# Expert choice on Trainium2: a threshold search with three bits a step, counted on TensorE, and a new order of lists and logits

## What was changed

The search sets three bits a step: 7 candidates in 10 steps instead of 3 in 15. The sum within a partition on DVE is gone; DVE writes the comparisons as bf16 in two halves of 8 tiles, and PE sums them by 16 matmuls with ones, 8 as soon as a half is there. The count of the scores above the threshold is also made by 16 matmuls. One piece of expert 0 stands between two counts instead of one or two; the other pieces stand before the first list and between lists 0 to 3. Lists 4 to 6 move behind the first turns (transposes of gathered tokens) of the sparse experts. In both routed layers the logits of a chunk are computed between the transposes of the layer norm ahead of them, instead of all 16 tiles after the last transpose.

```diff
@@ layer_norm, tensor
             last.then_inc(trd, 1)
+            if c > 0:
+                s.after_chunk(pe, c - 1)
+        s.after_chunk(pe, NCH - 1)
@@ softmax_routing
-    def tensor(pe):
-        wait_loaded(pe)
-        for t in range(NT):
-            if t % 4 == 0:
-                xT_ready(pe, t // 4)
+    def chunk_logits(pe, c):
+        if c == 0:
+            wait_loaded(pe)
+        xT_ready(pe, c)
+        for t in range(4 * c, 4 * c + 4):
             last = nc.tensor.matmul(bank[:, t * E:(t + 1) * E], xT[:, 128 * t:128 * t + 128], wr[:, :],
                                     start=True, stop=True)
-        last.then_inc(logits, 1)
+        if c == NCH - 1:
+            last.then_inc(logits, 1)
@@ chosen_experts
-    CANDS = 3
-    STEPS = 15
+    CANDS = 7
+    STEPS = 10
@@ tensor
-        for n in range(STEPS + 1):
-            pe.wait_ge(partd, n + 1)
-            nc.tensor.matmul(cnt, ones[:, :], part[:, :], start=True, stop=True).then_inc(cntd, 1)
-            dense(2 - n % 2 if n < STEPS else 0)
+        for n in range(STEPS):
+            for half in range(2):
+                pe.wait_ge(partd, 2 * n + half + 1)
+                for t in range(8 * half, 8 * half + 8):
+                    last = nc.tensor.matmul(cnt, k.ones16[:, :], at_least[:, :, t, :], start=(t == 0), stop=(t == NT - 1))
+            last.then_inc(cntd, 1)
+            dense(1)
+        pe.wait_ge(partd, 2 * STEPS + 1)
+        for t in range(NT):
+            last = nc.tensor.matmul(cnt[:, 0:E], k.ones16[:, :], gt[:, t, :], start=(t == 0), stop=(t == NT - 1))
+        last.then_inc(cntd, 1)
...
-        for e in range(SPARSE):
+        dense(4)
+        for e in range(4):
             listing(e)
-            dense(2)
-        dense(PIECES)
+            dense(5 if e < 2 else PIECES)
         turn(0)
-        for e in range(SPARSE):
+        listing(4)
+        up_step(0)
+        turn(1)
+        listing(5)
+        up_step(1)
+        listing(6)
+        turn(2)
+        down_step(0)
+        for e in range(2, SPARSE):
             up_step(e)
             if e + 1 < SPARSE:
                 turn(e + 1)
-            if e > 0:
-                down_step(e - 1)
+            down_step(e - 1)
         down_step(SPARSE - 1)
@@ vector
-            link(nc.vector.tensor_tensor(ge3[:, :, :, :], G[:, :, :].unsqueeze(1).broadcast_to(by_cand),
-                                         cand[:, :, :].unsqueeze(2).broadcast_to(by_cand), ALU.is_ge))
-            nc.vector.reduce_sum(part[:, :].rearrange("p (c e) -> p c e", e=E),
-                                 ge3[:, :, :, :].rearrange("p c t e -> p c e t"), AX.X).then_inc(partd, 1)
+            for half in range(2):
+                ts = slice(8 * half, 8 * half + 8)
+                nc.vector.tensor_tensor(at_least[:, :, ts, :], G[:, ts, :].unsqueeze(1).broadcast_to(by_cand),
+                                        cand[:, :, :].unsqueeze(2).broadcast_to(by_cand), ALU.is_ge).then_inc(partd, 1)
...
-        link(nc.vector.tensor_tensor(eq[:, :, :], G[:, :, :], bc(thr), ALU.is_equal))
-        dve.sem_inc(flagd, 1)
-        link(nc.vector.tensor_tensor(gt[:, :, :], G[:, :, :], bc(thr), ALU.is_gt))
-        nc.vector.reduce_sum(part[:, 0:E], gt[:, :, :].rearrange("p t e -> p e t"), AX.X).then_inc(partd, 1)
+        nc.vector.tensor_tensor(gt[:, :, :], G[:, :, :], bc(thr), ALU.is_gt).then_inc(partd, 1)
+        nc.vector.tensor_tensor(eq[:, :, :], G[:, :, :], bc(thr), ALU.is_equal).then_inc(flagd, 1)
...
-        for e in range(SPARSE):
+        for e in range(4):
             if e > 0:
                 one_hot(e)
             take_list(e)
...
-        for q in range(NCH):
-            add_dense(q)
-        x_lower(0)
-        for q in range(NCH, CHUNKS):
-            add_dense(q)
-        for e in range(SPARSE):
+        x_lower(0)
+        one_hot(4)
+        take_list(4)
+        lower(0, 0)
+        lower(0, 1)
+        x_lower(1)
+        one_hot(5)
+        take_list(5)
+        lower(0, 2)
+        lower(0, 3)
+        one_hot(6)
+        take_list(6)
+        for q in range(CHUNKS):
+            add_dense(q)
+        for e in range(1, SPARSE):
             lower(e, 0)
             lower(e, 1)
             if e + 1 < SPARSE:
                 x_lower(e + 1)
             for f in range(2, FB):
                 lower(e, f)
-            if e > 0:
-                weigh(e - 1)
+            weigh(e - 1)
         weigh(SPARSE - 1)
```

More of the change, by code:

```diff
@@ L151, in layer_norm @@
     s.x_ready, s.xT_ready = x_ready, xT_ready
+    s.after_chunk = lambda pe, c: None
     def vector(dve):
@@ L727, in sync @@
             sp.dma_start(br[:, :], br_d.partition_broadcast(128)).then_inc(loaded, 16)
-    def tensor(pe):
-        wait_loaded(pe)
-        for t in range(NT):
-            if t % 4 == 0:
-                xT_ready(pe, t // 4)
+    def chunk_logits(pe, c):
[3 more added lines that the diff above has]
+        for t in range(4 * c, 4 * c + 4):
             last = nc.tensor.matmul(bank[:, t * E:(t + 1) * E], xT[:, 128 * t:128 * t + 128], wr[:, :],
                                     start=True, stop=True)
-        last.then_inc(logits, 1)
+        if c == NCH - 1:
+            last.then_inc(logits, 1)
+    s.chunk_logits = chunk_logits
     def vector(dve):
@@ L757, in scalar @@
         nc.scalar.activation(ez[:, :, :], z[:, :, :], ACT.Exp).then_inc(ezd, 1)
-    s.sync, s.tensor, s.vector, s.scalar = sync, tensor, vector, scalar
+    s.sync, s.vector, s.scalar = sync, vector, scalar
     return s
@@ L795, in chosen_experts @@
     keep = sb(name + "_keep", [128, 2, CANDS + 1, E], FP32)
-    part = sb(name + "_part", [128, CANDS * E], FP32)
     need = sb(name + "_need", [128, E], FP32)
@@ L805, in chosen_experts @@
     gated = sb(name + "_gated", [128, DENSE, NT], FP32)
-    ge3 = sb.big(name + "_ge", [128, CANDS, NT, E], FP32)
-    gt = sb.big(name + "_gt", [128, NT, E], FP32)
+    at_least = sb.big(name + "_at_least", [128, CANDS, NT, E], BF16)
+    ge = sb.big(name + "_ge", [128, NT, E], FP32)
+    gt = sb.big(name + "_gt", [128, NT, E], BF16)
     eq = sb.big(name + "_eq", [128, NT, E], BF16)
@@ L827, in chosen_experts @@
     C = banks[7]
-    ge = ge3[:, 0, :, :]
     cnt = C[:, 0:CANDS * E]
@@ L1102, in vector @@
         link = partial(k.links, dve)
-        by_cand = [128, CANDS, NT, E]
+        by_cand = [128, CANDS, NT // 2, E]
         dve.wait_ge(setd, 2)
@@ L2484, in program @@
         ln1 = layer_norm(nc, sb, sem, k, "ln1", acc, m0.join, x, xT, banks[0:2])
+        ln0.after_chunk = r0.chunk_logits
         stages += [xs0, r0, m0, ln1]
@@ L2522, in program @@
         ln7 = layer_norm(nc, sb, sem, k, "ln7", acc, lambda eng, c: eng.wait_ge(m3.acc_done, 4 * 16 - 3 + c), x, None, None)
+        ln6.after_chunk = r3.chunk_logits
         stages += [xs, r3, g3, m3, ln7]
@@ L2587 @@
                                    p + 128 * np.arange(16)[None, :]], axis=1).astype(np.float32),
-        "c_bits": np.tile(np.array([[(c + 1) << (2 * (14 - n)) for c in range(3)] for n in range(15)], dtype=np.int32)[None], (128, 1, 1)),
+        "c_bits": np.tile(np.array([[(c + 1) << (3 * (9 - n)) for c in range(7)] for n in range(10)], dtype=np.int32)[None], (128, 1, 1)),
         "c_tri": np.stack([p > f, p < f, p <= f], axis=1).astype(np.float32),
```

## The program it belongs to

```python
def _L0_ffn_ref(x, Wr, W1, b1, W2, b2):      # E = 8, inner width 512
    k = max(MIN_CAPACITY, ceil(N * CAPACITY_FACTOR / E))   # 512 of N = 2048
    xt = x.reshape(N, D)
    scores = jax.nn.softmax(xt @ Wr, axis=-1)
    G, idx = jax.lax.top_k(scores.T, k)
    X_in = xt[idx]
    h = gelu(einsum('ekd,edh->ekh', X_in, W1) + b1)
    X_e = einsum('ekh,ehd->ekd', h, W2) + b2
    out = zeros((N, D)).at[idx.reshape(-1)].add((G[..., None] * X_e).reshape(E * k, D))
```

## Baseline

| what | value |
|---|---|
| median of 3 runs | 1123.63 us (1122.52 to 1123.68) |
| profiled execution, its own time | 1124.46 us |
| profiled execution, span in the trace | 1121.8 us |
| PE busy | 868.2 us (77%) |
| DVE busy | 752.6 us (67%) |
| ACT busy | 615.4 us (55%) |
| POOL busy | 439.9 us (39%) |
| share of the chain of waits | PE 46%, DVE 20%, POOL 15%, ACT 9%, issue 8% |

### Its profile

One profiled execution on the slowest core, in us unless ns is written; L12 is line 12 of the kernel. 1 busy time (PEld: TensorE's weight loads), 2 busy tenths in 40 slices (PEclk: granted clock), 3 DMA queues, 4 the chain that ended last, 5 costly groups with the idle time before them and its releaser, 6 DMA issues.

```text
span 1121.8 us, 22114 instructions
## 1 busy us (share of the span) xinstructions
PE 868.2 (77%) x7480; PEld 633.2 (56%) x7480; DVE 752.6 (67%) x1797; ACT 615.4 (55%) x1143; POOL 439.9 (39%) x486
## 2 busy tenths in 40 slices
PE   4899999999999968649805336799563259999994
PEld 3677888778887756435503326333352247766663
DVE  4677776777777646775507694544447766988886
ACT  3556666566665653207504304888441357888885
POOL 2545545455454330077862402000241561435352
PEclk9899999999999977968955555799866759999998
DMA  6000000100000011015340000000000000010001
GB/s 216 10 20 21 0 19 0 32 0 0 0 0 1 1 38 40 1 43 130 35 83 19 1 0 1 1 2 2 1 0 1 1 20 11 20 28 19 28 9 37
DMA packets 40089, 25.02 MB, mean 22 GB/s; under 512 B 6216, under 2 KB 37920, under 8 KB 40032
## 3 DMA queue, kind: packets, MB, share of 16 engines
q1 hardware_dynamic: 30880, 18.40, 5.7%
q0 software_dynamic: 4928, 3.79, 2.6%
q10 hardware_dynamic: 4224, 2.10, 0.7%
HBM read 18.18 MB, written 6.09 MB: 22 GB/s over the span
## 4 chain that ended last, share of the span: by engine, by line
PE 46%; DVE 20%; POOL 15%; ACT 9%; issue 8%; DMA 1%; ACTq 0%; SPq 0%; POOLq 0%; DVEq 0%
PE psum L454 9%; PE psum L426 5%; PE psum L1380 4%; PE psum L440 4%; ACT x L191 4%; PE psum L1392 4%; POOL m_sums L900 4%; POOL m_w L1348 3%; PE psum L1920 3%; POOL area L893 2%; PE psum L406 2%; ACT area L2035 2%; DVE a_nmax L609 2%; POOL area L654 2%; PE psum L401 2%
## 5 line engine op out<-in xcount | busy, mean ns | idle before, releaser
L538 ACT ACTIVATE area<-psum,a_nmax 128x128 f32<-128x128 f32 (+2 forms) x192 | 104.8, 581 | 110.8 <-DVE a_nmax L609 97.0
L454 PE MATMUL psum<-area 128*128 128x129 f32 x1152 | 157.4, 282 | 3.2 <-DVE acc L620 1.8
L654 POOL TENSOR_TENSOR area<-area 128x512 f32<-128x512 f32 x64 | 81.1, 1267 | 180.8 <-DVE area L602 180.7
L454 PEld LDWEIGHTS psum<-area 128*128 128x128 f32 x1152 | 138.6, 192 | 13.4 <-issue 3.9
L609 DVE TENSOR_REDUCE a_nmax<-psum 128x1 f32<-128x128 f32 (+7 forms) x128 | 97.0, 758 | 70.6 <-PE psum L429 68.6
L172 POOL TENSOR_TENSOR ln_rstd<-ln_var_eps,half_exponent 128x4 f32<-128x4 f32 x36 | 38.5, 1069 | 238.5 <-DVE ln_var_eps L162 238.0
L426 PE MATMUL psum<-area 128*128 128x512 f16 (+3 forms) x576 | 116.0, 329 | 4.7 <-ACT area L510 3.6
L1476 DVE TENSOR_TENSOR area<-area 128x512 f16<-128x512 f32 x128 | 88.4, 732 | 26.8 <-ACT area L1447 23.5
L548 ACT ACTIVATE area<-psum 128x128 f32<-128x128 f32 (+2 forms) x192 | 87.0, 488 | 25.9 <-PE psum L440 25.9
L1441 ACT ACTIVATE area<-psum,m_b1T 128x512 f32<-128x512 f32 x128 | 85.2, 687 | 28.3 <-DVE area L1476 18.4
L1392 PEld LDWEIGHTS psum<-area 128*128 128x128 f16 x1536 | 91.0, 98 | 16.0 <-issue 1.3
(11 more groups left out here) (318 smaller groups left out, 1774.9 us busy)
## 6 DMA issues: line engine op xcount, KB each, us to landing
m_w<-L_ffn_W_in SPq DMA_DIRECT2D x32, 128.0 KB, 2.1
area<-L_ffn_W_in SPq DMA_DIRECT2D x15, 256.0 KB, 3.1
x<-L_attn_x_in SPq DMA_DIRECT2D x4, 256.0 KB, 5.0
m_rows<-x SPq DMA_DIRECT2D x4, 256.0 KB, 2.4
m_sums<-x SPq DMA_DIRECT2D x4, 256.0 KB, 3.4
m_sums<-area SPq DMA_DIRECT2D x4, 256.0 KB, 3.6
acc<-m_sums ACTq DMA_DIRECT2D x4, 256.0 KB, 4.4
area<-m_sums ACTq DMA_DIRECT2D x4, 256.0 KB, 5.0
```

The costliest lines, as they stand in the source:

```text
L454: last = nc.tensor.matmul(o, PT[:, no % RING, j, :], vo[:, b, 4 * g + j, 0:129], start=(g == 0 and j == 0), stop=(4 * g + j == ORDER[p]))
L538: last = nc.scalar.activation(P[:, p % 2, 512 * hf:512 * hf + m], S[sl + hf][:, 0:m], ACT.Exp, bias=nmax[:, p % 2:p % 2 + 1])
L654: nc.gpsimd.tensor_tensor(qk32[:, r % 2, :], t1[:, (r + 1) % 2, :], t2[:, (r + 1) % 2, :], ALU.add).then_inc(qk_sum, 1)
```

## On the chip

New time over old: 0.9832, so faster.

The changed kernel took 1106.18 us (median of 4 runs, 1101.2 to 1106.5) against 1123.66 us before (1122.52 to 1124.18). The ratio on record is 0.9832, 95% interval 0.9809 to 0.9855; the two medians alone give 0.9844. The profiled execution took 1106.5 us with a span of 1104.2 us. Run again beside the kernel before on another occasion, it took 1104.79 us (1101.63 to 1105.86), ratio 0.9831, 0.9815 to 0.9848.

The account below looks back on a forecast made before the run. The search, a ring between DVE and PE, then POOL's 28 gathers and 28 scatters were taken to set the end. 16 + 3.6 - 2 gave 17.6 us less: 1106 us, 8 in 10 between 1100 and 1114.

Parts of the forecast that it names:

- The search: Threshold search between DVE and PE: steps of 2.5 to 2.7 us, 26 us for ten instead of some 42, 16 less.
- The logits: Logits matmuls behind the layer norm's last transpose: half would remain there, 1.8 us gained, as much estimated in the last layer.
- Lists and pieces: 13 more pieces of expert 0 behind the search, lists 5 and 6 waiting; POOL's gathers hide most, 2 us lost.
- The sum of 17.6 us: Whole kernel: 16 from the search plus 3.6 from the logits minus 2 for lists and pieces, 17.6 us less.
- The rival: PE at low clock brings lists late, POOL starves, first scatter waits: over 20 us lost, 1127 us; slower by over 0.2%: 0.04.

## Looking back

### Why the prediction was right in its sum and wrong in two of its terms

**The main cause: the sum within a partition left DVE for TensorE.** With three bits a step counted on DVE as before, the kernel took 1124.11 us beside 1123.93; with two bits a step, but counted on TensorE in two halves (and the new logits and lists), it took 1106.62 us beside 1124.59, ratio 0.9843; with both, 1104.79 us, ratio 0.9831. From the first candidate to the threshold the trace has 43.0 us before, 43.7 with three bits on DVE, 30.1 with two bits on TensorE and 27.5 in the changed kernel. Counting on TensorE is worth 13 us of this stretch, and the third bit, only once that is done, 2.6. The size of the step shows why: before, a step of 2.60 us held a reduce of 0.84 us; with two bits on TensorE it is 1.76 us, 0.84 less, although 16 matmuls stand in place of one: DVE waited 0.46 us for a count where it had mostly waited 0.49. Fifteen times 0.84 is 12.6 us. That this is so near to 13 is helped by two other differences that cancel: before, three counts were waited for 0.95 to 1.53 us, 2.4 us more than the rest, and with two bits on TensorE none was; and the wait for the first count, behind five pieces of expert 0, was 4.2 us there in place of 2.0.

The three long waits of the kernel before fall where TensorE's granted clock was down: 0.57 in 436 to 440 us, 0.51 in 443 to 446 and 0.66 in 453 to 458, between its two levels (1.2 and 2.4 GHz) and nearer the lower. From 430 to 450 us it was 1.00 in the changed kernel, with the search alone and with two bits on TensorE. With three bits on DVE it was 0.67 from 430 to 470 us, which cost that search little: its waits for a count were 0.52 to 0.77 us, at most 0.3 us more than in the changed kernel. So up to 2.4 us of the gain go with a clock that stays up; why it fell before, with PE busy 4.19 of the 5.4 us ahead of the first fall, and not in the changed kernel, with PE busy 14.15 of 20 us, is not shown.

The Trainium skill (VectorE: DVE Perf Modes, Rules for kernel authors) says of `tensor_reduce` on a hot path that it is the slowest DVE operation and advises to consider restructuring. The trace agrees for the reduce of the search, whose inner axis has a stride: 384 elements took 841 ns, the comparison that made them 558. It does not for a contiguous one: the sum of 128 elements in the softmax took 0.29 us, as long as a multiplication of 128, where the strided reduce of 128 took 0.38. Whether a contiguous layout would have shortened the search on DVE as well was not tried.

**The search, forecast at 16 us less: right.** A step was put at 2.5 to 2.7 us, and took 2.44, because the two comparisons took 1.16 us together (two rows of 0.63 had been added) and the wait for the count 0.47 (the 0.75 us a wait from which it was lowered was a mean of eleven waits of 0.49 and four longer ones). The search alone made the first expert layer, from POOL's first operation of the layer norm ahead of it to that of the next layer norm, 17.7 us shorter and the kernel 18.4 us faster (1106.19 beside 1124.59). The prediction credited the sum as a whole and did not see that ten steps in place of fifteen would be worth nothing with the reduce still there.

**The logits, forecast at 1.8 us in each of two layers: about right in the first layer, wrong in the last.** With the logits moved alone the kernel took 1120.94 us (ratio 0.9972); the first expert layer was 3.3 us shorter, of which some 0.7 (an estimate) are the five pieces of expert 0 ahead of the first count, which took 4.68 us at a granted clock of 0.73 where they had taken 5.38 at 0.61. When the move was added to the search, it was 2.0 us shorter (161.99 to 159.98 us, lists as before). The last layer gave nothing. There DVE splits the tokens before it reads the logits, and that split ends 0.6 us after a POOL operation of 5.36 us, in either order of the logits: 16.7 us after the layer norm's first POOL operation. The step that failed is that what held in the first layer was carried to the last one without a row from it.

The same four subtractions took 2.50 us in the first layer, with POOL all but idle, and 4.5 to 5.4 us beside POOL's operation: there the first of the four took 3.61 us (2.75 with the logits moved), the others 0.68 each, and both times the first ended 1.2 us before POOL's operation did. The Trainium skill (SBUF — State Buffer, Who interferes with whom) says that a DVE instruction with two SBUF inputs contends with a GpSimd instruction that reads SBUF. The trace agrees, with these numbers.

**Lists and pieces, forecast at 2 us lost because POOL would hide most: the mechanism right, the size too large.** No gap above 0.5 us stood between gathers and scatters in any run. With the lists put back the first expert layer took 159.98 us, with the new order 160.41 and 160.60. So half a microsecond at most, in single profiles, and counted one layer norm further on it is no loss at all (203.7 us beside 203.6 and 203.2); the whole kernels (ratios 0.9823 and 0.9831) cannot be told apart. The gathers before ended at 527.50 us, with the first scatter; the scatter at 529.43 us, which was taken for the first, is the second.

**The sum of 17.6 us.** Measured were 17.5 and, on the second occasion, 19.1 us. In the first profile the first expert layer alone was 19.3 us shorter, and tree attention (1.1 us) and the last expert layer (1.8 us) were longer. In a second profile of the same kernel neither was. So the closeness of 1106 to 1106.18 us is partly luck: the gain overestimated in the last layer's logits (1.8 us) and the loss overestimated in the lists (some 2 us) nearly cancel, and the search gave 1.7 us more than forecast, which those two longer stretches hide. Why those two stretches differ between executions stays open; in the longer profile of the last layer one POOL operation on the weights took 1.96 us where it took 1.35 before.

**The rival, lists brought so late that POOL starves at each and over 20 us are lost: did not happen.** The first gather came 19.1 us earlier, and POOL then needed 45.6 us for the gathers where it had needed 46.5.

### What to carry to other kernels

A search in steps pays for the work of a step as well as for its round trip: widen a step only when the work that grows with it is off the engine that sets the pace. A sum over partitions that TensorE makes anyway can take the sum within a partition too, as more accumulating matmuls; split in halves, the first half hides behind the operation that feeds them (what the split alone is worth was not measured). And a gain shown in one layer is to be looked up in the rows of the next before it is counted twice.

### What the runs showed of the hardware

- DVE's reduce over an inner axis with a stride cost far more for each element than a comparison: 128, 384 and 896 elements, in groups of 16, took 0.38, 0.84 and 1.76 us, 1.79 us for each further thousand, while the comparison of the same 384 and 896 elements took 0.56 and 1.09 us, 1.04 us per thousand.
- Eight bf16 matmuls of 56 columns with the same ones took 0.38 us with their weight loads. Sixteen of 24 columns took 0.63.
- A gather that POOL issues mostly took 0.94 us, and 2.1 to 3.1 us beside a one-hot comparison of 2.28 us on DVE, six times each before and after. This would be why the gathers need 46 us whatever the order of the lists: 28 of 1.25 us from start to start are 35 us, and six lengthened by some 1.7 us make 10 more (an estimate from these rows).
